# The scan of a recurrent layer: both halves of each state written step by step, weights' low halves by a product on TensorE, and the last stores on two queues

**Trace summary.** How to read it: one execution, slowest core, us unless ns; L and a number is a source line. 1 busy time by engine, 2 the same in 40 slices (tenths; PEclk the granted TensorE clock), 3 DMA queues, 4 the chain that set the end, 5 groups by cost and what they waited for, 6 DMA issues and landing times. The chain is left out here.

```text
span 5294.9 us, 213524 instructions
## 1 busy us (share of the span) xinstructions
PE 4524.0 (85%) x79177; PEld 3744.4 (71%) x79177; DVE 4172.0 (79%) x25401; ACT 2299.9 (43%) x10591; POOL 1725.2 (33%) x6044
## 2 busy tenths in 40 slices
PE   6898878878888788788787576899999999789899
PEld 5796666666666666666666465687777787568787
DVE  8999999999999999999999587677777777621123
ACT  4434433334334333343343565555555555432243
POOL 2444444444444444444443332232333222100000
PEclk5555555555555555555555788899999999899999
DMA  3000010010100100100001321222222222140221
GB/s 111 20 21 2 1 23 1 2 22 1 18 7 1 23 1 2 22 1 11 14 1 23 109 101 59 79 76 84 69 95 72 82 70 76 38 146 32 70 74 40
DMA packets 228443, 225.44 MB, mean 43 GB/s; under 512 B 81612, under 2 KB 151700, under 8 KB 227640
## 3 DMA queue, kind: packets, MB, share of 16 engines
q1 hardware_dynamic: 226416, 216.25, 13.5%
q0 software_dynamic: 448, 0.69, 0.1%
q10 hardware_dynamic: 904, 0.15, 0.0%
HBM read 160.37 MB, written 56.67 MB: 41 GB/s over the span
## 5 line engine op out<-in xcount | busy, mean ns | idle before, releaser
L411 PEld LDWEIGHTS bank<-tanh_parts,w_lo 128*128 128x128 f16 x32768 | 1037.6, 105 | 836.0 <-ACT tanh_parts L263 806.6
L263 ACT ACTIVATE tanh_parts<-ys 128x8 f16<-128x8 f32 x4096 | 858.9, 210 | 1735.9 <-DVE ys L543 1735.9
L411 PE MATMUL bank<-tanh_parts,w_lo 128*128 128x4 f16 x32768 | 1211.4, 169 | 447.5 <-ACT tanh_parts L263 305.3
L419 PE MATMUL bank<-tanh_parts,w_hi 128*128 128x8 f16 x32768 | 1180.0, 173 | 24.2 <-DVE tanh_parts L533 17.0
L419 PEld LDWEIGHTS bank<-tanh_parts,w_hi 128*128 128x128 f16 x32768 | 1037.3, 104 | 31.3 <-DVE tanh_parts L533 21.6
L543 DVE TENSOR_TENSOR_SCAN ys<-mix,bank 128x24 f32<-128x24 f32 x4096 | 823.9, 203 | 101.1 <-PE bank L419 33.7
L264 ACT ACTIVATE tanh_full<-ys 128x8 f32<-128x8 f32 x4096 | 804.6, 196 | 0.0
L533 DVE TENSOR_TENSOR tanh_parts<-tanh_full,tanh_parts 128x8 f16<-128x8 f32 x4096 | 646.3, 164 | 1.6 <-ACT tanh_full L264 1.1
L1383 POOL TENSOR_TENSOR t_w_qk<-t_raw_qk,t_w_qk 128x512 fp32r<-128x512 f32 x128 | 168.2, 1336 | 683.6 <-ACT t_w_qk L1547 683.6
L759 PE MATMUL t_bank<-t_x,t_w_qk 128*128 128x512 f32 x1536 | 361.5, 391 | 12.8 <-DVE t_x L1803 12.8
L759 PEld LDWEIGHTS t_bank<-t_x,t_w_qk 128*128 128x128 f32 x1536 | 290.1, 189 | 74.0 <-DVE t_x L1803 13.5
(11 more groups left out here) (210 smaller groups left out, 9271.4 us busy)
## 6 DMA issues: line engine op xcount, KB each, us to landing
t_raw_qk<-L_cond_qkv_w_dram SPq DMA_DIRECT2D x128, 256.0 KB, 3.2
t_raw_vo<-L_cond_qkv_w_dram SPq DMA_DIRECT2D x16, 1024.0 KB, 5.1
t_raw_vo<-L_cond_out_w_dram SPq DMA_DIRECT2D x16, 1024.0 KB, 5.1
n<-t_parts SPq DMA_DIRECT2D x14, 1024.0 KB, 6.6
u_t<-u_out SPq DMA_DIRECT2D x32, 256.0 KB, 2.7
swapped_t<-u_out SPq DMA_DIRECT2D x256, 32.0 KB, 1.9
u<-u_t SPq DMA_DIRECT2D x32, 256.0 KB, 2.6
swapped<-swapped_t SPq DMA_DIRECT2D x32, 256.0 KB, 2.9
```

Of the source, the lines that this page charges most:

```text
L263: act.activation(tanh_parts[:, u, at, :, 0], ys[:, s, at, :, 2], ACT.Tanh, scale=1.0 / SCALE).then_inc(s_th, 1)
L411: pe.matmul(sums[:, :, 2], w_lo[:, w_of, k, m * P:(m + 1) * P], tanh_parts[:, u, k, :, 0], start=(m % 2 == 0 and k == 0), stop=False, skip ...
L419: last = pe.matmul(sums[:, :, 1:3], w_hi[:, w_of, k, m * P:(m + 1) * P], tanh_parts[:, u, k], start=False, stop=(m % 2 == 1 and k == C - 1 ...
```

**Timings so far.**

| | before |
|---|---|
| median of three runs | 5296.73 us |
| profiled execution | 5296.68 us, span 5294.9 us |
| VectorE busy | 4172.0 us (79%) |
| TensorE matmul busy | 4524.0 us (85%) |
| ScalarE busy | 2299.9 us (43%) |
| GpSimd busy | 1725.2 us (33%) |
| last step's result (the clip) | 2908.49 us |
| first load of the causal phase issued | 2939.26 us |

**Task.**

```python
def _derivative(q, p, drive, coupling, bias):
    i_couple = jnp.tanh(q) @ coupling.T
    dq = q - q ** 3 / 3.0 - p + drive + i_couple + bias
    dp = EPSILON * (q + ALPHA - BETA * p)
    return (dq, dp)
...
def scan_fn(carry, drive):
    q, p = carry
    q, p = _rk4_step(q, p, drive, coupling, bias)   # four derivatives, then a clip
    return ((q, p), q)
(_, _), q_trace_tbn = jax.lax.scan(scan_fn, (q0, p0), drive_tbn)
...
qkv = jnp.einsum('bse,oe->bso', x, Wqkv_w) + Wqkv_b    # x: the states of the scan
q = _apply_rotary(qkv[:, :, 0], cos, sin)
```

**Change tried.** GpSimd no longer writes `trace`. ScalarE writes, in each step, the state's high part (16 bit) into `states`, now in two buffers, and the scaled state into a small tile; GpSimd subtracts the two into the low part. The weights' turned blocks stay in their PSUM bank (two banks now): ScalarE writes the high part from there, TensorE adds the high part times minus the scaled identity to the bank, and ScalarE writes what is left as the low part. The turning is a product with the identity in place of a transpose. The groups of products start at step 4 of a chunk in place of 8, and v's products are in two loops of two passes with four steps in place of one of two with eight. In the last chunk half of the swapped stores are issued by ScalarE's queue. The causal phase's constants and the first row of x are loaded in the scan, after the first chunk's stores, and its ScalarE takes a rotated tile ahead of v's high part.

```diff
+        def store_swapped(queue, c, g, parts):
+            of = u_out[:, 2 * g:2 * g + 2, :].rearrange("p e (b t) -> p (e b) t", b=B)
+            for i in parts:
+                to = 16 * (i ^ 1)
+                queue.dma_start(swapped_dram[to:to + 16, 2 * g * B:(2 * g + 2) * B, c * CHUNK:(c + 1) * CHUNK],
+                                of[16 * i:16 * i + 16]).then_inc(s_u, 16)
...
                 if c == 0:
...
+                    sp.dma_start(held["identity"], io["const_identity"]).then_inc(s_held, 16)
...
+                    sp.dma_start(held["x"], x_dram[:, :, 0, :]).then_inc(s_held, 16)
...
                 store_qk(CHUNKS - 1, g)
+                store_swapped(sp, CHUNKS - 1, g, range(4))
...
+            def keep(t):
+                c, at = (t - 1) // CHUNK, (t - 1) % CHUNK
+                if at == 0 and c >= 2:
+                    act.wait_ge(s_group, GROUPS0 * (c - 1))
+                act.wait_ge(s_clip, t + 1)
+                act.activation(states[:, c % 2, 0, :, :, at], q[:, :, :], ACT.Copy, scale=STATE_SCALE / SCALE)
+                if t >= 3:
+                    act.wait_ge(s_split, t - 2)
+                act.activation(state[:, t % 2], q[:, :, :], ACT.Copy, scale=STATE_SCALE / SCALE).then_inc(s_kept, 1)
...
+                    if s == 0 and t >= 1:
+                        keep(t)
...
+            def turned_part(m, half, part):
+                if part == 0:
+                    act.wait_ge(s_turned, m + 1)
+                else:
+                    act.wait_ge(s_rest, m + 1)
+                of = turn_bank[m % 2][:, half * 2 * P:(half + 1) * 2 * P].rearrange("p (c n) -> p c n", c=2)
+                act.activation(wq[:, part, 2 * half:2 * half + 2, m * P:(m + 1) * P], of, ACT.Copy,
+                               scale=TURN_SCALE).then_inc(s_whi if part == 0 else s_free, 1)
...
+                if j % 2 == 1 and 0 <= j // 2 - 1 < C:
+                    act.wait_ge(s_free, FREE_TURNS + done + j - 1)
+                    store_swapped(act, CHUNKS - 1, j // 2 - 1, range(4, 8))
...
-                last = pe.matmul(fill_bank[:, c * P:(c + 1) * P], rows[:, m % 4, c * P:(c + 1) * P], identity[:, :],
-                                 is_transpose=True, start=(c == 0), stop=(c == C - 1), skip_group_check=True)
+                last = pe.matmul(turn_bank[m % 2][:, c * P:(c + 1) * P], rows[:, m % 4, c * P:(c + 1) * P], identity[:, :],
+                                 start=(c == 0), stop=False, skip_group_check=True)
...
+            def less_high(m):
+                pe.wait_ge(s_whi, 2 * m + 2)
+                pe.matmul(turn_bank[m % 2][:, :].rearrange("p (c n) -> p c n", c=C), less_identity[:, :], wq[:, 0, :, m * P:(m + 1) * P],
+                          start=False, stop=True, skip_group_check=True).then_inc(s_rest, 1)
...
-                one_step(t, None if odd else lambda s: turn(m, s))
+                if odd:
+                    one_step(t, lambda s: less_high(m) if s == STAGES - 1 else None)
+                else:
+                    one_step(t, lambda s: turn(m, s))
...
-                with pe.Fori(0, 2) as pair:
-                    for n in range(2):
+                for pair in range(2):
+                    with pe.Fori(0, 2) as n:
                         for i in range(4):
...
-            def weights_low(m, half):
-                g.wait_ge(s_whi, 2 * m + half + 1)
...
-                    g.tensor_copy(high, of).then_inc(s_hi, 1)
...
-                    g.tensor_tensor(low, of, high, ALU.subtract).then_inc(s_split, 1)
...
+            def state_low(t, of, c, at):
+                g.wait_ge(s_kept, t)
+                high, low = [states[:, c % 2, part, :, :, bass.ds(at, 1)].rearrange("p c b o -> p c (b o)") for part in (0, 1)]
+                tt(low, state[:, of], high, ALU.subtract).then_inc(s_split, 1)
...
-                kept = own(tt(trace[:, :, :, bass.ds(at, 1)].rearrange("p c b o -> p c (b o)"), q[:, :, :], by_state, ALU.mult))
...
-                if behind is not None:
-                    after(kept)
-                    behind()
+                if low is not None:
+                    state_low(t, *low)
```

More of the change, by code:

```diff
@@ L67 @@
 ADA_AT, ADA_PER, ADA_SLOTS = 32, 3, 4
-TURN_AT, CHUNK, SPLIT_STEPS, GROUPS0 = 8, 64, 8, 12
+TURN_AT, CHUNK, GROUPS_FROM, GROUPS0 = 8, 64, 4, 12
 CHUNKS = T // CHUNK
@@ L77, with scan_phase @@
 KEY_SCALE = float(1.0 / np.sqrt(D // 16))
-def scan_phase(nc, io, x_dram, u_dram, swapped_dram, v_dram, ada_dram):
+def scan_phase(nc, io, x_dram, u_dram, swapped_dram, v_dram, ada_dram, held):
     sems = []
@@ L99, in scan_phase @@
         bias_s = sb("bias_s", [P, C], F32)
-        trace = sb("trace", [P, C, B, T + 1], F32)
         tanh_parts = sb("tanh_parts", [P, 2, C, B, 2], F16)
@@ L125, in scan_phase @@
         ada_bank, fill_bank = ps("ada_bank"), ps("fill_bank")
+        turn_bank = [fill_bank, ps("turn_bank")]
         wq = wT[:, :, :, :].rearrange("p i c d -> p (i c d)").bitcast(F16).rearrange("p (a c n) -> p a c n", a=2, c=C)
-        scaled = sb("scaled", [P, 2, D], F32)
-        states = sb("states", [P, 2, C, B * CHUNK], F16)
+        less_identity = sb("less_identity", [P, P], F16)
+        states = sb("states", [P, 2, 2, C, B, CHUNK], F16)
+        state = sb("state", [P, 2, C, B], F32)
         u_out = sb("u_out", [P, 2 * C, B * CHUNK], F32)
@@ L148, in scan_phase @@
         s_now, s_factors = sem("s_now"), sem("s_factors")
-        s_trace = sem("s_trace")
+        s_kept = sem("s_kept")
         s_table, s_out = sem("s_table"), sem("s_out")
@@ L153, in scan_phase @@
         s_wq = [sem(f"s_wq{i}") for i in range(4)]
-        s_qk_bias, s_key, s_turned, s_free, s_whi, s_wlo = [sem("s_" + n) for n in ("qk_bias", "key", "turned", "free", "whi", "wlo")]
-        s_hi, s_split, s_tail, s_group, s_u = [sem("s_" + n) for n in ("hi", "split", "tail", "group", "u_out")]
+        s_qk_bias, s_key, s_turned, s_free, s_whi, s_rest = [sem("s_" + n) for n in ("qk_bias", "key", "turned", "free", "whi", "rest")]
+        s_split, s_group, s_u, s_less, s_held = [sem("s_" + n) for n in ("split", "group", "u_out", "less", "held")]
         block = ctx.enter_context(nc.Block())
@@ L165, in chunk_of @@
         def chunk_of(t):
-            c, at = t // CHUNK, t % CHUNK - SPLIT_STEPS
+            c, at = t // CHUNK, t % CHUNK - GROUPS_FROM
             return c, at // 4 if c >= 1 and 0 <= at < 4 * GROUPS0 else None, at % 4
+        def store_swapped(queue, c, g, parts):
[4 more added lines that the diff above has]
+                                of[16 * i:16 * i + 16]).then_inc(s_u, 16)
         @block.sync
@@ L209, in store_qk @@
             def store_qk(c, g):
-                at = slice(c * CHUNK, (c + 1) * CHUNK)
                 of = u_out[:, 2 * g:2 * g + 2, :].rearrange("p e (b t) -> p (e b) t", b=B)
[L213 to L216, removed]
+                sp.dma_start(u_dram[:, 2 * g * B:(2 * g + 2) * B, c * CHUNK:(c + 1) * CHUNK], of).then_inc(s_u, 16)
             def store_v(c, pair):
@@ L225, in _ @@
                     store_qk(c, g)
+                    store_swapped(sp, c, g, range(8))
                 for pair in range(2):
@@ L230, in _ @@
                     sp.dma_start(ada_dram, ada[:, :, :]).then_inc(s_out, 16)
+                    sp.dma_start(held["identity"], io["const_identity"]).then_inc(s_held, 16)
+                    sp.dma_start(held["mask"], io["const_mask"][:, 0:P]).then_inc(s_held, 16)
+                    sp.dma_start(held["cos"], io["const_cos"]).then_inc(s_held, 16)
+                    sp.dma_start(held["sin"], io["const_sin"]).then_inc(s_held, 16)
+                    sp.dma_start(held["x"], x_dram[:, :, 0, :]).then_inc(s_held, 16)
+                    with nc.allow_non_contiguous_dma(reason="512 bias values, once"):
+                        sp.dma_start(held["v_bias"], io["L0_attn_Wqkv_b"][2 * D:3 * D].rearrange("(m p) -> p m", p=P)).then_inc(s_held, 16)
             done = FREE_TURNS + GROUPS0 * (CHUNKS - 1)
@@ L238, in _ @@
             sp.wait_ge(s_out, 16)
+            sp.wait_ge(s_held, 16 * 6)
             sp.wait_ge(s_u, 16 * STORES * CHUNKS)
@@ L246, in _ @@
                 act.dma_start(bias_c[:, :], io["L0_cond_bias"].rearrange("(c p) -> p c", p=P)).then_inc(s_small, 16)
+            act.wait_ge(s_small, 48)
+            act.activation(less_identity[:, :], identity[:, :], ACT.Copy, scale=-1.0 / TURN_SCALE).then_inc(s_less, 1)
             act.wait_ge(s_pre, 1)
@@ L269, in ada_block @@
                 act.activation(ada[:, m, :], ada_bank[:, m * B:(m + 1) * B], ACT.Identity, bias=ada_bias[:, m:m + 1]).then_inc(s_ada_done, 1)
[L271 to L279, removed]
-                else:
-                    act.wait_ge(s_free, 2 * m + half + 1)
-                    act.activation(wq[:, 0, 2 * half:2 * half + 2, m * P:(m + 1) * P], scaled[:, m % 2, of].rearrange("p (c n) -> p c n", c=2),
-                                   ACT.Copy).then_inc(s_whi, 1)
+            def turned_part(m, half, part):
```

(155 more changed lines are left out.)

**Outcome.** Faster: a run takes 1.0% less time than it did.

The change takes the kernel from 5297.36 to 5243.92 us, medians of four runs each (5296.2 to 5300.87, and 5241.32 to 5249.49): a ratio of 0.9899, 95% interval 0.9882 to 0.9917, that is, 1.0% less time.

The account below looks back on a forecast made before the run. VectorE was taken to set the scan's pace, with known slow behind GpSimd's wide operations. The terms 22 + 12 - 3 + 1.5 + 6 + 6 = 44.5 us, off 5296.7, gave 5254 us after rounding up, between 5238 and 5272.

Parts of the forecast that it names:

- GpSimd's wide operations: Scan: without them VectorE's known no longer waits; 56 steps that split the states gain 0.39 us each, 22 us.
- plain step: Scan: a step without state splitting or weight turning, taken as some 5.45 us from VectorE's counts; no change was forecast.
- the small subtraction on GpSimd: Every scan step: a GpSimd subtraction replaces the 228 ns scaling; counted as nothing.
- its other side: Scan: copies or moved subtraction delay VectorE 0.1 us in each of 512 steps, 51 us lost, about 5304 us; slower 0.05.
- The copies on ScalarE: Every scan step: two small copies where ScalarE idles about 0.8 us before each stage's first tanh; counted as nothing.
- The 24 steps in which the attention's weights are turned: Scan: known no longer waits behind GpSimd's wide operations, 0.49 us a step, 12 us gained; subtracting products cost about 3 us.
- the product that subtracts the high part: Scan, TensorE: twelve such products may cost 0.2 us each, about 3 us.
- the conversion of the last states: Behind the last step: it delays the products by 1 to 2 us; 1.5 us gained in the sum.
- the stores: Behind the last step: one queue issues them until 8.7 us behind the last result's start; two queues gain about 6 us.
- Start of the next phase: It starts 10.3 us after its first load, behind v_bias and v_in; constants in place and less loaded gain 6 us.

**Why the prediction held its range, and where its sum was wrong.**

The kernel went from 5297.4 to 5243.9 us, inside the forecast of 5254 (5238 to 5272). The path was right: in the scan VectorE waited behind GpSimd's wide operations, and these are gone. But two terms, one that gains some 27 us and one that loses some 24, were missing and nearly cancelled, and that is luck. With the missed gain taken out again the kernel took 5279.3 us, above the forecast range; with the missed loss taken out it took 5219.5, below it.

- **Main cause, foreseen: GpSimd's wide operations are gone.** The forecast gave 22 us to the first eight steps of seven chunks, where GpSimd split the states; the profiled executions show 21.1 (5.75 and 6.03 us a step before, 5.54 and 5.49 after). The mechanism is shown by replacing the split, in the kernel before, by fills of 525 ns that read nothing: VectorE's 128x16 instruction that makes known, a term of the second stage, went from 553 to 161 ns, a step to 5.51 us, the kernel from 5299.8 to 5278.1. The Trainium skill ("SBUF — State Buffer", section "Who interferes with whom") has the rule: a VectorE instruction with two SBUF inputs contends with a GpSimd instruction that reads SBUF, and not with one that only writes it. The traces agree: known ended with the 0.40 us copy that reads, and ran in 0.16 us beside the 0.53 us fill.
- **Main cause, missed: the loop of v's products.** In each of seven chunks TensorE runs 16 steps with v's products, before the change as one loop of two passes with eight steps, after it as two loops of two passes with four. The forecast put nothing for this. TensorE's program lost 2.9 to 6.6 us whenever it jumped back over the body of eight steps, 27.2 us in all. With only this loop shortened in the old kernel the time fell from 5299.8 to 5269.7 us; with only this loop put back in the new kernel it was 5279.3 in place of 5243.9. The forecast took its plain step from one stretch, 362 to 416 us, in which there is no such jump, and a mean of 5.5 us over the 48 steps with products of a chunk hides a single one of 8.4 to 12.1. The list of waits had it, as 27.2 and 2.6 us of "issue" ahead of TensorE's coupling products.
- **Counted as nothing, and not nothing: the small subtraction on GpSimd.** It took the place of a scaling of 228 ns, but it also moved, to just ahead of known, and it lasts 264 ns: known rose from 161 to 237 ns and a plain step from 5.45 to 5.49 us. With a fill at its place, ScalarE's copies kept, the scan fell from 2823.9 to 2800.1 us, 23.8 us or 0.046 us a step, and the kernel to 5219.5. (Some 18 of these 23.8 us stand in the steps that the forecast took as unchanged; the rest makes the gains in the others smaller.) This is the loss that the forecast named as its other side, at half the size (0.1 us a step). The copies on ScalarE were rightly taken as free.
- **The 24 steps in which the attention's weights are turned: 7.6 us gained, 9 forecast (12 less 3).** The cost was put on the wrong product. A step with the product that subtracts the high part took 5.54 us, hardly more than a plain one (5.49); a step with the turning took 5.80. TensorE's timeline gives the reason, though it was not tried alone: a 128x128 block turned by a product with the identity has two records there, 0.77 us together, in place of one transpose of 0.45 us, and TensorE's next product follows without a gap.
- **Behind the last step: 6.7 us gained up to the next phase's first load, 7.5 forecast.** The forecast gave 1.5 to the conversion of the last states, which held the products up, and 6 to the stores. The two traces divide it otherwise. The products started 0.4 us earlier (1.0 us behind the last clip, 1.4 before), but ScalarE, which now also issues stores, had the last result of v ready 19.43 us behind the clip, 19.47 before: nothing of that term arrived. The last store's issue ended 21.1 us behind the clip, 27.8 before, which is the whole 6.7 us. A kernel with only the stores divided was not run.
- **Start of the next phase: 2.9 us gained, 6 forecast.** The constants no longer hold GpSimd, but the load of v_in still holds ScalarE, 9.1 us behind the first load (11.8 before), and VectorE's rotation of the first tile stands behind v's low part, which waits for ScalarE. The phase itself then took 4.6 us less; the three profiled kernels with its new code took 333.6 to 335.0 us there, the three with its old code 338.5 to 340.4. Which part of the change does that was not tried.

**What to carry to other kernels.**

In a step that repeats 512 times, 0.05 us is worth as much as a stall of 4 us in each of seven places: read single steps, not the mean of a stretch, and look for "issue" in the waits of the engine that has the long program. When work moves from rare wide operations to a small one in each step, ask where in the step the small one starts and which instruction of the bound engine runs beside it. What decided here whether GpSimd holds such a VectorE instruction is whether it reads: a fill of 525 ns cost it nothing, a copy of 399 ns held it to its end.

**What the runs showed of the hardware that was not expected.**

- In these kernels a TensorE loop with a body of eight steps lost 2.9 to 6.6 us at each jump back, and its 8 or 9 instruction packets of 16 KB were brought in again (72 to 74 more packets in seven jumps). With only the loop shortened in the old kernel, bodies of four steps with the same products, 4 packets each, had none in their second pass and lost nothing that shows. Where between four and eight the limit lies was not tried.
- A GpSimd fill of 525 ns left VectorE's two-input instruction at 161 ns, while a GpSimd subtraction of 264 ns brought it to 237.
